# First attention: 32-row score tiles, O^T and V copied by ScalarE, the value bias folded into the output bias

**Trace summary.** The page is one execution under the profiler, slowest core; times in us unless marked ns, Lnnn a source line. Parts: engine busy times, 40 slices in busy tenths (PEclk is TensorE's granted clock), DMA queues, the critical chain, the costliest instruction groups (busy, mean ns, idle before and its releaser), DMA issues. The chain is left out here.

```text
span 782.3 us, 24404 instructions
## 1 busy us (share of the span) xinstructions
PE 653.4 (84%) x8474; PEld 545.4 (70%) x8474; DVE 608.0 (78%) x1908; ACT 521.8 (67%) x1170; POOL 484.5 (62%) x629
## 2 busy tenths in 40 slices
PE   0578977978878658899877879999999999999975
PEld 0457766766767445799856777888788788878853
DVE  6389999999999862486646778887888788878883
ACT  0679968868869226445433677778777877787763
POOL 3434446657657564354467887787778777876550
PEclk9999989889989859999997999999999999999985
DMA  6580001101110011455410001001100110010000
GB/s 168 163 295 29 22 21 35 42 28 42 35 31 19 22 39 33 116 144 156 130 34 15 16 22 30 23 23 29 30 23 22 30 29 23 22 30 21 7 9 18
DMA packets 52239, 39.67 MB, mean 51 GB/s; under 512 B 7192, under 2 KB 48792, under 8 KB 51736
## 3 DMA queue, kind: packets, MB, share of 16 engines
q1 hardware_dynamic: 35216, 24.07, 10.5%
q0 software_dynamic: 4096, 8.40, 3.5%
q10 hardware_dynamic: 12808, 5.65, 2.6%
HBM read 25.38 MB, written 12.71 MB: 49 GB/s over the span
## 5 line engine op out<-in xcount | busy, mean ns | idle before, releaser
L528 POOL TENSOR_TENSOR p_pr<-p_pr,p_rc 128x512 f32<-128x512 f32 x64 | 67.8, 1060 | 74.5 <-DVE p_rc L649 73.2
L481 ACT ACTIVATE p_qm<-ps_q,p_bqm,cst 128x128 f32<-128x128 f32 x256 | 92.9, 468 | 0.8
L1185 PEld LDWEIGHTS p_w<-l_wo,p_oT 128*128 128x128 f32 x512 | 67.7, 213 | 31.7 <-issue 22.6
L535 POOL DMA_INDIRECT slots_in<-p_x,idx_all x64 | 63.9, 998 | 31.8 <-DVE idx_all L635 16.9
L1185 PE MATMUL p_w<-l_wo,p_oT 128*128 128x128 f32 x512 | 73.0, 302 | 11.1 <-DVE p_y L1424 5.6
L1283 POOL DMA_INDIRECT p_gy<-slots_out,idx_all x64 | 67.5, 1055 | 19.9 <-issue 15.2
L341 PE MATMUL ps_s<-p_kb,p_qm 128*128 128x128 f32 x512 | 72.5, 303 | 0.0
L341 PEld LDWEIGHTS ps_s<-p_kb,p_qm 128*128 128x128 f32 x512 | 70.0, 219 | 0.0
L1334 DVE TENSOR_REDUCE p_mx<-p_s 128x8 f32<-128x512 f32 x64 | 43.8, 684 | 28.4 <-PE p_s L1125 28.4
L862 POOL COPY p_gus<-gu 128x256 f32 x80 | 34.0, 427 | 49.4 <-PE p_psg L878 39.8
L1142 PE MATMUL p_r<-p_xT,l_wq 128*128 128x128 f32 x512 | 63.0, 276 | 1.2 <-ACT p_xT L1240 0.7
(11 more groups left out here) (213 smaller groups left out, 1902.9 us busy)
## 6 DMA issues: line engine op xcount, KB each, us to landing
p_xe<-slots_in SPq DMA_DIRECT2D x80, 64.0 KB, 2.1
slots_out<-p_ye ACTq DMA_DIRECT2D x80, 64.0 KB, 2.0
p_cT<-in_ctx_twice SPq DMA_DIRECT2D x32, 128.0 KB, 2.0
x_all<-in_x SPq DMA_DIRECT2D x8, 256.0 KB, 6.1
out_x<-p_y SPq DMA_DIRECT2D x32, 64.0 KB, 1.6
p_cT<-in_ctx_turned SPq DMA_DIRECT2D x27, 64.0 KB, 1.9
slots_in<-p_zeros SPq DMA_DIRECT2D x1, 1024.0 KB, 5.1
gu<-in_L_ffn_gate_w SPq DMA_DIRECT2D x1, 1024.0 KB, 6.4
```

Of the source, the lines that this page charges most:

```text
L481: last = act.activation(qm[p][:, :, j, :], ps_q[:, 0, :].rearrange("p (b s) -> p b s", b=2), ACT.Identity, bias=bqm[:, j:j + 1], scale=mas ...
L528: g.tensor_tensor(probs, probs, rc[p][:, 8 * b:8 * b + 8].unsqueeze(2).broadcast_to([P, 8, S]), ALU.mult).then_inc(pr_done, 1)
L535: g.indirect_dma_start(xbuf, bass.IndirectOffsetOnAxis(ap=idx_all[:, t, k:k + 1], axis=0), x2[:, t, :], None, bounds_check=ZERO - 1, oob_i ...
L1185: last = pe.matmul(ps_w[:, 0:D], oT[p][:, c, :, :], wo[:, c, :], start=(c == 0), stop=(c == HP - 1))
```

**Starting point.**

- time, median of 3 (lowest to highest): 783.84 us (783.4 to 784.05)
- profiled execution: 784.27 us
- its span: 782.3 us
- busy: TensorE matmul, weight load: 653.4 us (84%), 545.4 us (70%)
- busy: VectorE, ScalarE, GpSimd: 608.0 us (78%), 521.8 us (67%), 484.5 us (62%)
- mean granted TensorE clock: 0.933 of full speed

**Computes.**

```python
q = _to_heads(query @ Wq + bq)
k = _to_heads(key @ Wk + bk)
v = _to_heads(value @ Wv + bv)
scores = jnp.einsum('bhqd,bhkd->bhqk', q, k) / jnp.sqrt(jnp.float32(D_HEAD))
...
attn = jax.nn.softmax(scores, axis=-1)
ctx = jnp.einsum('bhqk,bhkd->bhqd', attn, v)
ctx = ctx.transpose(0, 2, 1, 3).reshape(B, S, D)
return ctx @ Wo + bo
...
x = x + _L0_xattn_ref(_layernorm(x, axis=-1), ctx_1024, ctx_1024, ...)
x = x + _L0_ffn_ref(_layernorm(x, axis=-1), ...)      # 16 experts, top 2, with a capacity
x = x + _L1_xattn_ref(_layernorm(x, axis=-1), ctx_1024, ctx_1024, ...)
x = x + _L1_ffn_ref(_layernorm(x, axis=-1), ...)
```

**Modification.** The query copies under a mask are four instead of eight, and the keys are one plain copy; scores are made by 64x64 tiles of 32 rows, 16 products a tile in two halves, between which the output projection of tile n-2 and one transpose are put. O^T is made by 16 products of 64 columns, two of which add up in each region, so that it needs no joining; ScalarE copies it. ScalarE also copies V, without bias; bv is multiplied by Wo once and added to bo at the start. The output projection and what follows it come one turn later, and the layer norm's transpose of a tile is made two turns ahead of its scores instead of three.

```diff
-        X2, LOG, RANK, SCAT = -5, -6, -7, -10
-        BACK, AHEAD = 10, 4
+        X2, LOG, RANK, SCAT = -6, -7, -8, -11
+        BACK, AHEAD = 11, 3
...
 # tensor
+            pe.matmul(ps_o[:, 256:256 + D], bv[:, 0:1].broadcast_to([P, P]), wo[:, :], start=True, stop=True).then_inc(bias_mm, 1)
+            pe.wait_ge(bias_set, 1)
...
                     pe.wait_ge(k_done, t + 1)
                     pe.wait_ge(qm_done, t + 1)
-                    for b in range(2):
-                        ge(pe, sub_done, 2 * t - 1 + b)
-                        for j in range(4):
-                            last = pe.matmul(ps_s[:, b, j, :, :], qm[p][:, b, 2 * j:2 * j + 2, :], kb[p][:, b, :, :], start=True, stop=True)
-                        last.then_inc(s_mm, 1)
+                    ge(pe, sub_done, 2 * t)
+                    for n in range(4):
+                        b, j, jp = n // 2, n % 2, 0
+                        for r, x in ((0, 0), (1, 1), (0, 1), (1, 0)):
+                            rows = slice(32 * (2 * r + jp), 32 * (2 * r + jp) + 32)
+                            ins = pe.matmul(ps_s[64 * x:64 * x + 64, r, b, jp, j, :], qm[p][rows, b, 2 * j + x, :], kT[p][rows, b, :], start=True, stop=True)
+                            if n == 3:
+                                ins.then_inc(s_half, 1)
+                if ts.has(-2):
+                    t, p = ts.at(-2)
+                    pe.wait_ge(oT_done, t + 1)
+                    ge(pe, x1_done, t)
+                    pe.matmul(ps_o[:, 256:256 + D], oT[p % 2][:, :], wo[:, :], start=True, stop=True).then_inc(ao_mm, 1)
+                if ts.has(2):
+                    t, p = ts.at(2)
+                    pe.wait_ge(xln_done, t + 1)
+                    ge(pe, x2T_done, t - 2 + LOG)
+                    pe.transpose(ps_x[:, 0, :], xln[p % 2][:, :], ident).then_inc(turned_x, 1)
+                if ts.has(0):
+                    t, p = ts.at(0)
+                    p %= 2
+                    pe.wait_ge(s_half, 4 * t + 4)
+                    for n in range(4):
+                        b, j, jp = n // 2, n % 2, 1
...
                 if ts.has(-1):
                     t, p = ts.at(-1)
                     p %= 2
+                    pe.wait_ge(vb_done, t + 1)
                     ge(pe, x1_done, t)
+                    ge(pe, oT_done, t)
+                    pe.wait_ge(pT_done, 2 * t + 2)
                     for b in range(2):
-                        pe.wait_ge(pT_done, 2 * t + 1 + b)
-                        for j in range(4):
-                            last = pe.matmul(ps_o[32 * j:32 * j + 32, b, :], vb[p][:, b, j, :, :], pT[p][:, b, j, :], start=True, stop=True)
-                    last.then_inc(o_mm, 1)
+                        for x in range(2):
+                            for q in range(4):
+                                ins = pe.matmul(ps_o[32 * q:32 * q + 32, S * b:S * b + S], vb[p][:, b, q, 40 * x:40 * x + 32],
+                                                pT[p][:, q // 2, 2 * b + q % 2, S * x:S * x + S], start=(x == 0), stop=(x == 1))
+                                if b == 1 and x == 1:
+                                    ins.then_inc(o_mm, 1)
...
 # scalar
+                if ts.has(-1):
+                    t, p = ts.at(-1)
+                    act.wait_ge(o_mm, 4 * t + 4)
+                    ge(act, ao_mm, t - 1)
+                    act.activation(oT[p % 2][:, :], ps_o[:, 0:P], ACT.Copy).then_inc(oT_done, 1)
+                if ts.has(1):
+                    t, p = ts.at(1)
+                    act.wait_ge(v_mm, t + 1)
+                    for j in range(2):
+                        rows = slice(64 * j, 64 * j + 64)
+                        last = act.activation(vb[p % 2][rows, :, :, :].rearrange("p b g (x m) -> p (b g) x m", m=48)[:, :, :, 16 * j:16 * j + 8],
+                                              ps_v[rows, 0:256].rearrange("p (n j x c) -> p n j x c", j=2, x=2, c=D0)[:, :, j, :, :], ACT.Copy)
+                    last.then_inc(vb_done, 1)
...
-                    for r in range(2):
-                        rows = slice(64 * r, 64 * r + 64)
-                        last = act.activation(kb[p][rows, :, r, :], ps_q[rows, 1, :].rearrange("p (b s) -> p b s", b=2), ACT.Identity, bias=bk[rows, :])
-                    last.then_inc(k_done, 1)
-                    for j in range(8):
+                    act.activation(kT[p][:, :, :].rearrange("p b s -> p (b s)"), ps_q[:, 1, :], ACT.Identity, bias=bk[:, :]).then_inc(k_done, 1)
+                    for j in range(4):
...
 # vector
+            v.wait_ge(bias_mm, 1)
+            v.tensor_tensor(bo[:, :], ps_o[:, 256:256 + D], bo[:, :], ALU.add).then_inc(bias_set, 1)
...
+                    v.wait_ge(s_mm, 4 * t + 4)
                     ge(v, turned_p, 2 * t - 2)
...
-                    v.tensor_scalar(od[:, :, :], ps_o[:, 0:2, S:2 * S], odd, None, ALU.mult).then_inc(od_done, 1)
...
-                    v.scalar_tensor_tensor(oT[p % 2][:, :, :], ps_o[:, 0:2, 0:S], even, od[:, :, :], ALU.mult, ALU.add).then_inc(oT_done, 1)
...
-                    for r in range(2):
-                        rows = slice(64 * r, 64 * r + 64)
-                        ins = v.tensor_tensor(
-                            vb[p % 2][rows, :, :, r, :],
...
-                            ALU.add)
-                    ins.then_inc(vb_done, 1)
```

More of the change, by code:

```diff
@@ L40 @@
 C_MASK = 384
-C_EVEN, C_ODD = 392, 393
 C_IOTA = 394
@@ L215, in phase1 @@
         xT = [sb(f"p1_xT{i}", [D, P]) for i in range(2)]
-        kb = [sb(f"p1_kb{i}", [P, 2, 2, S]) for i in range(2)]
-        qm = [sb(f"p1_qm{i}", [P, 2, 8, S]) for i in range(2)]
-        pr = [sb(f"p1_pr{i}", [P, 2, 4, 2, S]) for i in range(2)]
+        kT = [sb(f"p1_kT{i}", [P, 2, S]) for i in range(2)]
+        qm = [sb(f"p1_qm{i}", [P, 2, 4, S]) for i in range(2)]
+        pr = [sb(f"p1_pr{i}", [P, 2, 2, 2, 2, S]) for i in range(2)]
         mx, sm, rc = ([sb(f"p1_{n}{i}", [P, 16]) for i in range(2)] for n in ("mx", "sm", "rc"))
         pT = [sb(f"p1_pT{i}", [P, 2, 4, P]) for i in range(2)]
-        vb = [sb(f"p1_vb{i}", [P, 2, 4, 2, 2 * D0]) for i in range(2)]
-        od = sb("p1_od", [P, 2, S])
-        oT = [sb(f"p1_oT{i}", [P, 2, S]) for i in range(2)]
+        vb = [sb(f"p1_vb{i}", [P, 2, 4, 96]) for i in range(2)]
+        oT = [sb(f"p1_oT{i}", [P, P]) for i in range(2)]
         x2 = sb("p1_x2", [P, NT, D])
@@ L271, in phase1 @@
         pre_ld, pre_mm, pre_done = sem("pre_ld"), sem("pre_mm"), sem("pre_done")
-        pre_ps = [ps_s[:, h, :, :, :].rearrange("p j h k -> p (j h k)") for h in range(2)] + [ps_p[:, h, :, :].rearrange("p j n -> p (j n)") for h in range(2)]
+        pre_ps = [ps_s[:, h, :, :, :, :].rearrange("p b i j k -> p (b i j k)") for h in range(2)] + [ps_p[:, h, :, :].rearrange("p j n -> p (j n)") for h in range(2)]
         PRE_SHARE = {}
@@ L337, in turn @@
                     pe.wait_ge(qm_done, t + 1)
-                    for b in range(2):
-                        ge(pe, sub_done, 2 * t - 1 + b)
-                        for j in range(4):
-                            last = pe.matmul(ps_s[:, b, j, :, :], qm[p][:, b, 2 * j:2 * j + 2, :], kb[p][:, b, :, :], start=True, stop=True)
-                        last.then_inc(s_mm, 1)
+                    ge(pe, sub_done, 2 * t)
[22 more added lines that the diff above has]
+                        b, j, jp = n // 2, n % 2, 1
+                        for r, x in ((0, 0), (1, 1), (0, 1), (1, 0)):
+                            rows = slice(32 * (2 * r + jp), 32 * (2 * r + jp) + 32)
+                            ins = pe.matmul(ps_s[64 * x:64 * x + 64, r, b, jp, j, :], qm[p][rows, b, 2 * j + x, :], kT[p][rows, b, :], start=True, stop=True)
+                            if n == 3:
+                                ins.then_inc(s_mm, 1)
                 if ts.has(-1):
@@ L345, in turn @@
                     p %= 2
-                    for b in range(2):
-                        pe.wait_ge(pr_done, 2 * t + 1 + b)
-                        ge(pe, pT_done, 2 * t - 1 + b)
+                    for i, r in enumerate(ORDER):
+                        pe.wait_ge(pr_done, 2 * t + 1 + i)
+                        ge(pe, pT_done, 2 * t - 1 + i)
                         for j in range(4):
-                            last = pe.transpose(ps_p[:, b, j, :], pr[p][:, b, j, :, :], ident)
+                            last = pe.transpose(ps_p[:, r, j, :], pr[p][:, r, j // 2, j % 2, :, :], ident)
                         last.then_inc(turned_p, 1)
@@ L354, in turn @@
                     pe.wait_ge(x2_done, t + 1)
-                    pe.wait_ge(xT_done, (t + 3 - LOG) if not isinstance(t, int) else min(t + 3 - LOG, NT))
+                    pe.wait_ge(xT_done, min(t + 3 - LOG, NT))
                     pe.transpose(ps_x[:, 1, :], x2[:, t, :], ident).then_inc(turned_x2, 1)
@@ L369, in turn @@
                     pe.wait_ge(x2T_done, t + 1)
-                    pe.wait_ge(vb_done, (t + 1 - LOG) if not isinstance(t, int) else min(t + 1 - LOG, NT))
```

(142 more changed lines are left out.)

42 lines of the change are left out of this document (18 added, 24 removed).

**Estimate beforehand.** VectorE was taken to bound the first attention; of 35 us removed there, 22 to 24 us would arrive, with pipeline start and end about cancelling and later phases unchanged, giving 761 us, between 748 and 775 us.

**After the run.** Change in run time: +5.1%.

| | before | after |
|---|---|---|
| time, median (lowest to highest) | 783.94 us (783.4 to 785.37, 4 runs) | 825.25 us (818.94 to 827.42, 4 runs) |
| profiled execution, its span | 784.27, 782.3 us | 826.47, 824.7 us |
| mean granted TensorE clock | 0.933 | 0.864 |
| VectorE busy over the span | 608.0 us | 588.4 us |
| first maximum of tile 0, and of tile 31 | 32.3, 262.5 us | 32.2, 297.2 us |

The kernel became slower: the ratio is 1.0511, with a 95% interval of 1.045 to 1.0572. The 31 turns between the first maxima of tile 0 and tile 31 took 230.2 us before and 265.0 us after, so 34.8 of the 42.4 us by which the span grew lie in these turns; the other 7.7 us lie behind the first maximum of tile 31 (824.7 - 297.2 = 527.5 us against 782.3 - 262.5 = 519.8 us).

What follows compares the result with a forecast made beforehand.

Steps and rivals of the forecast that it cites:

- VectorE sets the pace and loses about 1.1 us of work a tile, 35 us in all: First attention: VectorE is the limit; dropping masked O^T passes and biased V copy saves 35 us over 32 turns.
- The chain that remains, by way of GpSimd and the exponential, allows turns of about 5.8 us: First attention, one tile's reciprocal to the next: normalisations, transposes, copy, exponential and sum take about 5.8 us, unshortened by VectorE.
- 22 to 24 us off the turns: First attention's turns: those without routing gain perhaps 0.4 us, the others about 1 us, in all 22 to 24 us.
- The extra turn at the end costs 1 to 2 us and the shorter start gives that back: First attention's ends: one more pipeline turn last costs 1 to 2 us; one less first returns about as much.
- ScalarE does not become longer: First attention: ScalarE gains an O^T copy and two small V copies but halves eight masked query copies; no longer overall.
- The way to a slower kernel: narrow tiles that do not overlap, about 810 us: First attention's scores on TensorE: products keep their price, about 0.8 us more a turn, 810 us; chance of slower 0.10.

**Why the prediction was wrong.**

**The main cause.** The change put the second half of the scores behind the transpose of the tile that VectorE normalises last in its turn, and let VectorE's next turn wait for both halves. With the output projection and that transpose put behind the scores (below: the repaired order), and nothing else altered, the kernel took 775.26 us instead of 825.25 us (before the change: 783.94 us). With the order left as changed and the tile merely made earlier by VectorE it took 786.17 us. In the changed kernel the order thus accounts for 50 us, most of it the wait for the late tile. It does so together with the narrow score products: with products of 128 rows in their place the kernel took 807.61 us, and the repaired order took only 4.8 us more off it (802.78 us); by the trace alone, TensorE there waits for one of ScalarE's copies instead.

**How the loss is paid.** Partly as the wait itself. At full clock a turn without routing took 6.18 us in the first tiles and 7.19 us later on; before the change it took 6.20 us in both places, and with the repaired order it takes 5.5 and 5.95 us. The rest comes through TensorE's clock. Each score product now takes a quarter of the array's rows and half its columns; with the waits on top the granted clock fell from 0.96 to 0.66 between 180 and 220 us, being 0.50 for long stretches, and there a turn took 9.25 us with TensorE busy 92%. In that stretch neither ingredient alone kept the clock down: with 128-row scores at the same order it was 0.92, with the narrow scores at the repaired order 0.96. Wide extra products, put into a gap of TensorE with the order unchanged, brought it to 0.87 and the time to 802.43 us, 23 of the 50 us; narrow ones of about the same duration left it at 0.63 and the time at 853.26 us. Why the clock falls stays open: with the tile made earlier by VectorE, the narrow scores ran 30 us at 0.50 without that wait.

Point by point:

- *VectorE sets the pace and loses about 1.1 us of work a tile, 35 us in all.* The pieces went, but the term was mis-sized: over the whole execution VectorE's busy time fell from 608.0 to 588.4 us, 19.6 us or 0.6 us a tile. The normalisation of a tile, which the change moved under a multiplication on GpSimd, rose from a mean of 379 to 670 ns. With the tile made earlier it took 359 ns, and VectorE's busy time was 577.9 us, 30.1 us less than before. That VectorE set the pace before is borne out: with the repaired order it is busy 38.5 of 40 us again.
- *The chain that remains, by way of GpSimd and the exponential, allows turns of about 5.8 us.* This was the step that failed: it named one chain and left out another that the diff itself makes. VectorE's last piece, the transpose, the second half of the scores and VectorE's next maximum form a loop, and it held the turn at 6.18 to 7.19 us at full clock, with VectorE idle 1.15 us in front of its first maximum; between 60 and 340 us these waits come to 48.7 us, where they were 0.4 us before. The waits are written in the diff; the forecast counted what they take off and add, not in which order they stand. With the repaired order the turns came near 5.8 us (5.5 to 6.0), but there VectorE is busy nearly all the time, so that does not show that the forecast's chain sets them.
- *22 to 24 us off the turns.* The 31 turns from the first maximum of tile 0 to that of tile 31 took 265.0 us instead of 230.2, so 34.8 us more. With the repaired order they took 212.0 us, 18.2 us less than before: somewhat less than forecast (from the traced execution, at 770.55 us the fastest of its four).
- *The extra turn at the end costs 1 to 2 us and the shorter start gives that back.* Mis-sized: from the first maximum of tile 31 to the first expert product (the phase behind the first attention) it took 51.2 us before, 55.2 us after and 55.9 us with the repaired order, so 4 to 5 us more, while the first maximum came at 32.2 us, where it was 32.3. Over all that lies behind tile 31's first maximum the growth is 7.7 us after the change and 5.1 us with the repaired order (768.7 - 243.8 = 524.9 against 519.8 us). The rest of the 7.7 us falls into the experts, and no run tells why.
- *ScalarE does not become longer.* Right: the O^T copy takes 270 ns, each V copy 271 ns, and its busy time fell from 521.8 to 493.9 us.
- *The way to a slower kernel: narrow tiles that do not overlap, about 810 us.* The direction happened, not the mechanism. The change makes 32 score products a tile, 16 in each half (not 16 in all, as the section on the change says), four times the eight of before and not twice as many as the forecast counted. Even so, at full clock each half, 32 instructions, takes 0.69 us, so both take 1.4 us, where the old scores took 1.95 us. The tiles overlap well; what went with them is the clock.

**What to carry to other kernels.**

When a change moves a piece within an in-order engine's turn, write down for each piece what it waits for and who waits behind it; a piece that waits for the other engine's last step must not stand in front of what that engine's next turn starts with. A time taken off the limiting engine is lost when such a loop ends in it: here the turn stayed at 6.18 us, or grew to 7.19. And where TensorE's work is replaced by small tiles, look at the granted clock of that stretch first: here TensorE was busy 92% of a stretch and still ran at half rate.

**What the runs showed of the hardware.**

**Wide and narrow products of the same duration left different clocks.** The stretches stand at 1.00 or 0.50 of full speed. Two kernels differ only in the width of extra products whose result nothing uses, put into the same gap of TensorE's turn. With products of 32 rows by 64 columns TensorE was busy 94% of the time between 180 and 220 us at a mean clock of 0.63, with products of 128 by 128 81% at 0.87. The Trainium skill, page "TensorE: Matmul & The Clock Gate", section "HAM oscillation — how this bites in real kernels", puts such a loss down to idle gaps between bursts of products, after which the clock drops to half. The drop to half agrees with these traces; gaps alone do not explain these two kernels, since filling the same gap with narrow products of 1.07 us a turn did not help and with wide ones of 1.03 us did.

**The low clock can last.** In the kernel with the tile made earlier by VectorE, the same code ran turns of 8.83 us at 0.50 between 60 and 90 us, where TensorE waited 2.9 of 30 us for anybody (for the copies of the transposed probabilities), and of 5.6 to 6.0 us at 1.00 later on. The ten times of that kernel spread over 21.7 us.

**GpSimd holds VectorE up.** The normalisation of a tile (L749) took a mean of 670 ns after the change, where the same piece (L726) took 379 ns before; it now falls into GpSimd's multiplication of the probabilities (L558), and in the later turns without routing it takes 1.08 us and lasts until GpSimd is done. From the kernel with the repaired order:

```profile
120.97 2.04 POOL L558 TENSOR_TENSOR p_pr<-p_pr,p_rc 128x512 f32<-128x512 f32 x2 [1.01 <-DVE p_rc L681]
...
122.02 1.08 DVE L749 TENSOR_SCALAR p_xln<-x_all,p_mv,p_rs 128x128 f32<-128x128 f32 x1
```

It ends at 123.10 us, GpSimd at 123.01. GpSimd's multiplication itself took 1062 ns before and 1055 ns after. Made earlier in the turn the normalisation took a mean of 359 ns and a median of 340. The Trainium skill, page "SBUF — State Buffer", section "Who interferes with whom", says that VectorE's `tensor_scalar` can use a port pair that it shares with GpSimd, and that whoever issues first holds the pair for the whole instruction while the other is blocked. The trace agrees with 1.08 us against 0.34.
